# Attention over channels' heads: a projection group's products together twice a pair, scores in four banks, first weights spread over the first groups, and another order of the tail

## The edit

In the first phase the q weights alone are rounded ahead of the first product; the twelve others are loaded and rounded between the first groups, and the first four groups are worked on together, as each slice of the input arrives. In the second phase the scores by key have four banks instead of three, one of which is the projection's. A pair's 36 projection products stand in two blocks of 18, one behind the value products of step 0, the other behind those of step 4; the second score tile of a step comes behind the values; rounding of the head's low part stands at step 5 instead of 6. SP's order within a pair is not touched. The tail reads whole rows of `a` ahead, takes the last head from SBUF, and works on six groups of the last twelve up to their last input before it waits for it.

```diff
@@ project_phase
+    ROUND_WITH = {0: (6, 7), 1: (8,), 3: (9,), 4: (10, 11), 5: (12, 13), 6: (14, 15), 7: (16, 17)}
+    LOAD_WITH = {0: (7, 8, 9), 1: (10,), 2: (11,), 4: (12, 13), 5: (14, 15), 6: (16, 17)}
...
+            def first_groups():
+                for kt in range(KT):
+                    pe.wait_ge(xn_lo_done, kt + 1)
+                    pe.wait_ge(w_hi_done, kt + 1)
+                    for g in range(RING):
+                        w = w_hi[:, 0, kt, g * P:(g + 1) * P]
+                        pe.matmul(psum[:, g, :], w, xn_hi[:, 0, kt, :], start=(kt == 0), stop=False)
+                        pe.matmul(psum[:, g, :], w, xn_lo[:, 0, kt, :], start=False, stop=False)
+                for g in range(RING):
+                    for kt in range(KT):
+                        if g == 0:
+                            pe.wait_ge(w_lo_done, kt + 1)
+                        mm = pe.matmul(psum[:, g, :], w_lo[:, 0, kt, g * P:(g + 1) * P], xn_hi[:, 0, kt, :], start=False, stop=(kt == KT - 1))
+                    mm.then_inc(group_done, 1)
...
-            high_weights(0)
+            for n in range(KT):
+                high_weights(n)
             act.wait_ge(norm_done, 1)
             for kt in range(KT):
                 normalise(0, 0, kt)
-            high_weights(1)
-            high_weights(2)
...
+                        if known(unit) and unit == 0:
+                            for n in ROUND_WITH.get(g, ()):
+                                high_weights(n)
@@ attend_phase
-    RING = 3
+    SCORE_BANKS = (0, 1, 2, 7)
-    OUT_BY_STEP = (5, 4, 5, 4, 5, 4, 5, 4)
-    UNITS_BY_STEP = ((1, 1, 1),) + ((0, 1, 1),) * 6 + ((0, 1, 0),)
+    OUT_AT = (0, MT // 2)
+    UNITS_BY_STEP = ((1, 1, 1, 0),) + ((0, 0, 1, 1),) * (MT - 2) + ((0, 0, 1, 0),)
-    SUMS_AT, SUM_COPY_AT, RECIP_AT, DIVIDE_AT, HIGH_AT, LOW_AT = 1, 2, 3, 4, 6, 6
+    SUMS_AT, SUM_COPY_AT, RECIP_AT, DIVIDE_AT, HIGH_AT, LOW_AT = 1, 2, 3, 4, 5, 5
@@ tensor, pair
                 for t in range(MT):
-                    begun, early, late = units(t) if not last else ((), (), ())
-                    for unit in begun:
-                        scores_by_query(*after(p, m, u), unit)
-                    if t == 0 and not first:
-                        values(p - 1, m - 1, None, MT - 1)
+                    front, behind, late, end = units(t)
+                    maxima(front)
+                    if t == 0:
+                        if not first:
+                            values(p - 1, m - 1, None, MT - 1)
+                        if at_least(p, LAG):
+                            group(0)
+                    maxima(behind)
                     scores_by_key(p, m, t, 0)
-                    for unit in early:
...
-                        scores_by_query(*after(p, m, u), unit)
-                    if at_least(p, LAG):
...
-                        output(small, n % KT, PRODUCTS[i:i + OUT_BY_STEP[t]],
...
                     scores_by_key(p, m, t, 1)
-                    for unit in late:
-                        scores_by_query(*after(p, m, u), unit)
+                    maxima(late)
                     if t > 0:
                         values(p, m, u, t - 1)
                     if t == SUMS_AT and not first:
-                        add_up(p - 1, m - 1, (p + 1) * UNITS + sum(map(sum, UNITS_BY_STEP[:t + 1])) if not last else NP * UNITS)
+                        pe.wait_ge(exp_done, (p * MT + SUMS_AT + 1) * 4)
+                        add_up(p - 1, m - 1)
+                    if t == OUT_AT[1] and at_least(p, LAG):
+                        group(1)
+                    maxima(end)
@@ tensor, tail
+            for n in range(KT):
+                if LAST_BANKS[n] == 5:
+                    pe.wait_ge(un_done, NP)
+                output_last(n, PRODUCTS[:-3])
+            for n in range(KT):
+                output_last(n, PRODUCTS[-3:])
+            for n in range(KT, 2 * KT):
...
+                output_last(n, PRODUCTS)
```

More of the change, by code:

```diff
@@ L144, in _, with load_weights @@
                 sp.dma_start(x_raw[:, n * XP:(n + 1) * XP, :], x_v[0, :, n * XP:(n + 1) * XP, :]).then_inc(x_first_in[n], 16)
-            for n in range(3 * KT):
+            def load_weights(n):
                 src = weights[n // KT].rearrange("(p k) o -> p k o", k=KT)[:, n % KT, :]
@@ L152, in _ @@
                     sp.dma_start(raw[:, r, :], src).then_inc(raw_in[r], 16)
+            for n in range(EARLY + 2):
+                load_weights(n)
             def batch(b, last):
@@ L161, in batch @@
                             sp.dma_start(x_raw[:], x_v[bass.ds(b + 1, 1)]).then_inc(x_in, 16)
+                        if known(b) and b == 0 and half == 0:
+                            for n in LOAD_WITH.get(g, ()):
+                                load_weights(n)
                         sp.wait_ge(lo_done, (b * S.HALVES + half) * PER_HALF + g + 1)
@@ L189, in variance_product @@
                 pe.matmul(psum[:, RING + 1, 0:1], avg[:], spread[:], start=True, stop=True).then_inc(var_ps, 1)
+            def first_groups():
[12 more added lines that the diff above has]
+                    mm.then_inc(group_done, 1)
             def project(b, half, last):
                 unit = b * S.HALVES + half
-                for g in range(PER_HALF):
+                begun = known(unit) and unit == 0
+                if begun:
+                    first_groups()
+                for g in range(RING if begun else 0, PER_HALF):
                     r = g % RING
@@ L199, in project @@
                             pe.wait_ge(xn_lo_done, unit * KT + kt + 1)
-                        if known(unit) and unit == 0 and g in (0, KT, 2 * KT):
+                        if begun and g in (KT, 2 * KT):
                             pe.wait_ge(w_lo_done, g + kt + 1)
@@ L232, in _, with high_weights @@
         def _(act):
[L233 to L239, removed]
+            def high_weights(n):
+                if n < EARLY:
+                    act.wait_ge(early_in[n], 16)
+                else:
+                    act.wait_ge(raw_in[(n - EARLY) % 2], 16 * ((n - EARLY) // 2 + 1))
+                act.copy(w_hi[:, n // KT, n % KT, :], weight_rows(n)).then_inc(w_hi_done, 1)
             def normalise(unit, half, kt):
@@ L273, in _ @@
         def _(pool):
+            pool.wait_ge(norm_done, 1)
             for w in range(3):
@@ L390, in attend_phase @@
     QUARTER = P // 4
-    SUMS_AT, SUM_COPY_AT, RECIP_AT, DIVIDE_AT, HIGH_AT, LOW_AT = 1, 2, 3, 4, 6, 6
-    HALF_STEP = MT // 2 - 1
+    SUMS_AT, SUM_COPY_AT, RECIP_AT, DIVIDE_AT, HIGH_AT, LOW_AT = 1, 2, 3, 4, 5, 5
     ADDS = 2 * (MT - 1)
     GROUPS_OF = 2 * KT
-    assert sum(OUT_BY_STEP) == 6 * KT and sum(OUT_BY_STEP[:MT // 2]) == 3 * KT
     assert sum(map(sum, UNITS_BY_STEP)) == UNITS and MT == 8 and 2 * DH == P
-    assert BODY % SLOTS == 0 and BODY % V_SLOTS == 0 and (BODY * MT) % EXPS == 0 and (BODY * MT * 4) % RING == 0
-    scores = psum[:, 0:RING, :]
+    assert BODY % SLOTS == 0 and BODY % V_SLOTS == 0 and (BODY * MT) % EXPS == 0
     rows = psum[:, 3:5, :]
     heads = psum[:, 5:7, :]
-    totals = rows[:, 0, :]
     small = psum[:, 7, :]
+    totals = small
     half_of = (slice(0, DH), slice(DH, P))
@@ L435, in attend_phase @@
         a_of = [a[:, kt, :, :] for kt in range(KT)]
-        a_last = [(q, k)[kt % 2][:, kt // 2, :, 0:BANK] for kt in range(KT)]
+        a_last = [(q, k)[kt % 2][:, kt // 2, :, :] for kt in range(KT)]
+        y_last = p_all.rearrange("p i e n -> p (i e n)").rearrange("p (o h n) -> p o h n", h=2, n=BANK)
         wp_in = sem("wp_in")
@@ L466, in attend_phase @@
         x_in = [sem(f"res_in{r}") for r in range(2)]
+        x_last_in = sem("res_last_in")
+        last_done = sem("out_last_done")
+        y_last_done = sem("y_last_done")
+        y_last_out = sem("y_last_out")
         kt_done = sem("out_kt_done")
@@ L507, in units @@
             done = sum(map(sum, UNITS_BY_STEP[:t]))
-            first, second, third = UNITS_BY_STEP[t]
-            return (range(done, done + first), range(done + first, done + first + second),
-                    range(done + first + second, done + first + second + third))
+            ends = [done + sum(UNITS_BY_STEP[t][:n]) for n in range(5)]
+            return [range(a, z) for a, z in zip(ends, ends[1:])]
+        TAIL = 2 * (NP - LAG)
+        LAST = [(half, ot) for half in range(2) for ot in range(KT)]
+        LAST_BANKS = (1, 2, 3, 4, 5, 6, 0, 7, 1, 2, 3, 4)
         SETS = 3
@@ L634, in _ @@
             sp.wait_ge(s_ready, NP * MT * 4)
+            sp.wait_ge(o_out, (NP - 1) * 32)
             for kt in range(KT - 1):
-                load_a(None, B - 1, 0, kt, a_last, a_last_in)
+                sp.dma_start(f32(a_last[kt]), o_dram[:, bass.ds(((B - 1) * KT + kt) * P, P), :]
+                             .rearrange("s p n -> p s n")).then_inc(a_last_in[kt], 16)
+            gather_totals(NP - 1)
+            spread_recip(NP - 1)
+            sp.wait_ge(pv_done, NP * MT)
```

(124 more changed lines are left out.)

2 lines of the change are left out of this document (removed).

## What the kernel has to compute

```python
B, C, H, W = (8, 768, 32, 32); HEADS = 12; N = H * W   # 1024 positions, dh = 64
h = groupnorm(x, G=32, eps=1e-5)                       # no affine
q, k, v = (einsum('oc,bchw->bohw', W_, h).reshape(B, 12, 64, N) for W_ in (Wq, Wk, Wv))
attn = softmax(einsum('bhdn,bhdm->bhnm', q, k) / sqrt(64), axis=-1)
out = einsum('bhnm,bhdm->bhdn', attn, v).reshape(B, C, H, W)
return x + einsum('oc,bchw->bohw', Wp, out)
```

## Where the time went without the edit

| | us |
|---|---|
| median of 3 runs (lowest, highest) | 3687.15 (3686.24, 3688.14) |
| profiled execution, its own time | 3686.07 |
| its span | 3683.7 |
| PE busy | 3521.0 (96%) |
| POOL busy | 1847.0 (50%) |
| DVE busy | 1425.2 (39%) |
| ACT busy | 1157.7 (31%) |
| one addition on POOL (L677), mean | 2.386 |
| one maximum on DVE (L861), mean | 1.226 |
| load of one tile `a`, issue to landing, median | 4.9 |

### Its profile

The page is one execution under the profiler, slowest core; times in us unless marked ns, Lnnn a source line. Parts: engine busy times, 40 slices in busy tenths (PEclk is TensorE's granted clock), DMA queues, the critical chain, the costliest instruction groups (busy, mean ns, idle before and its releaser), DMA issues.

```text
span 3683.7 us, 51698 instructions
## 1 busy us (share of the span) xinstructions
PE 3521.0 (96%) x18656; PEld 2316.9 (63%) x18656; DVE 1425.2 (39%) x1739; ACT 1157.7 (31%) x1992; POOL 1847.0 (50%) x795
## 2 busy tenths in 40 slices
PE   4999999999999788899999999999999999999996
PEld 4898888888888644455555555555555555555545
DVE  3333323333232344444444444444444444444421
ACT  3111111121111144444443434444434444444440
POOL 3000000000000178877777777777777777777870
PEclk8999999999999899999999999999999999999998
DMA  5332342333323422244343343443433434434324
GB/s 187 116 133 103 143 145 100 134 108 142 143 97 109 152 92 93 93 143 147 111 141 119 117 150 118 140 146 115 139 110 121 149 115 140 149 116 141 113 74 167
DMA packets 262258, 466.53 MB, mean 127 GB/s; under 512 B 60960, under 2 KB 110240, under 8 KB 260768
## 3 DMA queue, kind: packets, MB, share of 16 engines
q1 hardware_dynamic: 262048, 463.76, 36.6%
HBM read 261.16 MB, written 201.72 MB: 126 GB/s over the span
## 4 chain that ended last, share of the span: by engine, by line
PE 59%; issue 2%; ACT 2%; DMA 2%; DVE 1%; POOL 0%; SPq 0%; POOLq 0%; ACTq 0%; DVEq 0%
PE psum L719 23%; PE psum L732 19%; PE psum L752 11%; PE psum L704 5%; ACT p_all L814 2%; PE psum L743 1%; DMA out<-y 1%; DVE half_max L861 1%; POOL sums L677 0%; DMA k<-k_parts 0%; DMA k<-o_parts 0%; DMA y<-in_x 0%; SPq L566 0%; POOL o L660 0%; DMA o_parts<-o_lo 0%
## 5 line engine op out<-in xcount | busy, mean ns | idle before, releaser
L677 POOL TENSOR_TENSOR sums<-sums,p_all 128x1024 f32<-128x1024 f32 x576 | 1358.9, 2386 | 205.3 <-ACT p_all L814 205.3
L861 DVE TENSOR_REDUCE half_max<-psum 128x2 f32<-128x1024 f32 x768 | 940.2, 1226 | 1270.7 <-PE psum L704 1246.8
L814 ACT ACTIVATE p_all<-psum 128x512 f32<-128x512 f32 x1536 | 834.4, 595 | 1103.2 <-PE psum L719 1094.7
L719 PE MATMUL psum<-q,k 64*128 64x512 f32 x4608 | 743.9, 427 | 52.6 <-ACT p_all L814 50.5
L732 PE MATMUL psum<-p_all,v 128*64 128x512 f32 x3072 | 743.4, 605 | 0.0
L719 PEld LDWEIGHTS psum<-q,k 64*128 64x128 f32 x4608 | 374.7, 185 | 512.8 <-issue 270.8
L685 POOL TENSOR_TENSOR wp<-sums,wp 128x1536 fp32r<-128x1536 f32 x1 | 3.5, 3456 | 1206.8 <-ACT wp L847 1206.8
L214 PE MATMUL psum<-xn_hi,w_hi 128*128 128x512 f32 x1152 | 451.3, 392 | 27.5 <-DVE stage L349 19.0
L752 PE MATMUL psum<-a,wp 128*128 128x512 f32 x1620 | 464.6, 416 | 0.0
L214 PE MATMUL psum<-xn_lo,w_hi 128*128 128x512 f32 x1152 | 450.4, 391 | 0.0
L214 PE MATMUL psum<-xn_hi,w_lo 128*128 128x512 f32 x1152 | 450.3, 391 | 0.0
(11 more groups left out here) (63 smaller groups left out, 2256.9 us busy)
## 6 DMA issues: line engine op xcount, KB each, us to landing
q_parts<-stage SPq DMA_DIRECT2D x192, 256.0 KB, 2.1
k_parts<-stage SPq DMA_DIRECT2D x192, 256.0 KB, 2.3
q<-q_parts SPq DMA_DIRECT2D x48, 1024.0 KB, 6.2
k<-k_parts SPq DMA_DIRECT2D x48, 1024.0 KB, 9.0
a<-o_parts SPq DMA_DIRECT2D x90, 512.0 KB, 4.9
v_rows<-stage SPq DMA_DIRECT2D x128, 192.0 KB, 2.1
v<-v_rows SPq DMA_DIRECT2D x48, 512.0 KB, 4.1
recip_all<-recip_rows SPq DMA_DIRECT2D x96, 256.0 KB, 3.9
```

The costliest lines, as they stand in the source:

```text
L677: pool.tensor_tensor(sums[:, m % 2, i, :], first, p_all[:, i, n, :], ALU.add).then_inc(added, 1)
L719: mm = pe.matmul(scores[:, r, :], left, right, start=(c == 0), stop=(c == 3))
L814: act.activation(p_all[:, i, (m * MT + t) % EXPS, h * BANK:(h + 1) * BANK], scores[:, r, :], ACT.Exp, scale=SCALE).then_inc(exp_done, 1)
L861: dve.tensor_reduce(half_max[:, :, t, h], of, AX.X, ALU.max, negate=True).then_inc(max_done, 1)
```

## On the chip

Faster: a run takes 2.4% less time than it did.

The kernel takes 3599.36 us (median of 4 runs, 3597.49 to 3600.93) against 3687.05 us: ratio 0.9762, 95% interval 0.9745 to 0.9779. The forecast was 3622 us.

The account below looks back on a forecast made before the run. PE, busy for 96% of the span, was taken to set the time through its idle stretches and switches between kinds of product. Start, tail, projection pairs, first seven pairs and new wait: 3687 - 18 - 27 - 65 - 18 + 63 = 3622 us, range 3580 to 3655.

Parts of the forecast that it names:

- The first seven pairs: Pairs 0 to 6, without projection: waited for a score bank; lose about 2.5 us each, down to POOL's 38: 18 less.
- Pairs with projection: 41 pairs: eight chunks become two, score halves adjacent, query tiles cost more: 1.6 us less a pair, 65 us less.
- The switch's price: On PE: four projection products take about 0.22 us extra, and the tile before them pays 0.33 instead of 0.23.
- The new wait: Every third pair: last two tiles a land near 9.7 us; PE waits about 4.5 us, 14 times: 63 us more.
- Tail: Last head taken from SBUF behind 90 ready products instead of travelling through DRAM: about 27 us less.
- Start: PE waits for four filled banks while ACT rounds all 18 weights; with the rounding spread, 18 us less.

## Review

### Why the prediction was right, and where it was not

The time, 3599 us against a forecast of 3622, lies in the stated range of 3580 to 3655, and the kernel got faster as forecast. But the largest term of the measured gain was sized at less than half, a pair's price was worked out by a reason that fell, and two further errors nearly cancelled. That the sum came so near is in part luck.

**What makes the kernel faster.** 87.7 us were gained by the medians, 85.8 by the profiled executions, which are split here. 41 us come from the first seven pairs, which have no projection and fell from 43.5 to 37.5 us each; 27 from the tail; 14 from the start. The other 41 pairs, the ones that the blocks are made for, gave only 4 us. In the first seven pairs PE had waited for a bank to write scores to; the fourth bank and the new order of work together took that wait away.

**The first seven pairs: mis-sized.** The prediction said that they waited for a score bank and would lose 2.5 us each, down to the 38 us that POOL needs: 18 us in all. These two figures don't fit each other. From the 43.5 us that such a pair took down to 38 are 5.5 us, which would have been 38 us in all, and the sum 3602 us. The floor was right and the 2.5 us was not: each pair lost 6 us, and now POOL is busy for 37.45 and PE for 37.40 of its 37.49 us. Nor does the bank's wait alone explain the gain. With the fourth bank alone these pairs took 42.6 us: the second query tile then waited 0.41 us for the maximum of the first, and the step stayed at 5.20 us. With the new order alone they took 46.1 us, since the score halves now stood together and the second waited 0.77 us for its own step's first exponent, where it had waited 0.53 us before. With both they took 38.7 us, and a step came down to 4.51 us. So in the old order the bank alone only uncovers the wait for the maximum, and the new order, which takes that wait away, needs the fourth bank.

**Pairs with projection: right net, wrong parts.** The prediction took 1.6 us off a pair, mostly because eight chunks of the projection became two and each switch costs about 0.33 us. Pairs in which no tile of the projection's input was late fell by 2.6 us, from 48.7 to 46.1, but not for that reason: with the two blocks alone, and three banks, such pairs took 50.9 us and the kernel 3864.7 us (the blocks stood between the two score halves there, not behind the values). In the kernel before, a chunk of four products lengthened a step by 0.55 us, less than its own 0.91 us, because it stood where PE waited for a bank; 36 products cost 48.7 - 43.5 = 5.2 us a pair. In the kernel after they cost 46.1 - 37.5 = 8.6 us, as much as 36 x 0.228 us and a little. By these lengths the blocks gave up 3.4 us of cover a pair, and the fourth bank and the order won 6 us: that is the 2.6 us. It is a split by subtraction; no run has the new order and four banks with the projection still in eight chunks. The switch's price is real, but small beside the cover. A score half next to its like takes 0.93 us, and with a product of another shape on one side or both 1.02 to 1.13 us. The Trainium skill, TensorEngine Tiling (Array Packing), Key Properties, says that a change of the tiling mode drains TensorE. The trace fits this with 0.1 to 0.2 us between these two cases, but it doesn't show a drain by itself: a half with its like on both sides also took 1.04 us when it came behind a wait of 0.53 us.

**The new wait: right, and priced too low.** The prediction said that in every third pair the last two tiles of the projection's input would come about 4.5 us late, 14 times, 63 us, because they stand behind the maxima and the head's store in SP's queue. There are 14 waits, of 4.7 to 6.2 us, 74.2 us in all. The landing was put 9.7 us into the pair; the prediction's own terms (issued at 3.4 us, the maxima 2 us later, 4.9 us to land) give 10.3, and in the pair shown here PE could go on at 11.0 us, as the wait behind the head's store had grown by 0.8 us. What was left out of the sum is the clock: in or right behind each wait TensorE fell to its lower level of 1.2 GHz, and in that pair six products took 2.97 us where they take 1.4 otherwise. With the head's store and these tiles sent ahead of the maxima and nothing else changed, the kernel took 3513.1 us, and pairs 7 to 47 took 91.7 us less by the profile, with the clock at 1.00 but for one stretch of 3.4 us. So the change is worth some 96 us in these pairs (2001.0 against 1905.3 us) and shows 4: what it gained there was spent on the late tiles. Two errors of the forecast nearly cancelled: 96 us gained instead of 65, and 92 us lost to the late tiles instead of 63.

**Tail: right.** Forecast 27 us less, measured 26.7. PE had stood 22.6 us for one tile of `a`; with the last head taken from SBUF and 90 products ready ahead of it, it stands 0.8 us. No run takes the changes of the tail apart.

**Start: nearly right.** Forecast 18 us less, measured 14. The wait of 19 us behind the rounding of the weights is gone, but the last two v weights are now sent behind the next batch's input; ACT waited 10.3 us for them and PE 6.9 us. The start was not taken apart by a run of its own either.

### What to carry to other kernels

Before gathering scattered work into a block, see what the pieces were covering: a piece that stands in front of a wait costs less than its own length, and the wait comes back when it leaves. When a wait is removed, look for the next one on the same step, here the wait for the maximum behind the wait for a score bank: test the two remedies alone and together before crediting either. Price a gain as the length now minus the floor, and check that the two and the gain fit. And when the consumer of a transfer is moved earlier, go through the queue that issues it: a load that needs nothing from the step's end shouldn't stand behind a transfer that does. The Trainium skill, Perfetto Trace Analysis, Optimization Strategy, says that a gap which repeats on the engine that should be full can mean that PSUM lacks room for the next tile. The trace agrees so far that PE waited for a score bank 63 times in the first seven pairs, 31.9 us in all, and no longer did with a fourth bank. The bank alone did not shorten the step, since the query tiles, which share two banks of their own, then had to wait for the maxima.

### What was not expected of the hardware

A wait of 5 us on TensorE was enough for the lower clock: the 9.0 us behind one of 5.55 us had 0.69, against 1.00 in the same window without the wait, and of the 91.7 us by which pairs 7 to 47 grew, 23 us were not waiting. Shorter waits did it too: with the blocks alone the clock fell at each of 14 waits of 3.0 to 3.5 us for `a`. With the tiles sent ahead it fell behind one wait of 1.95 us and did not at four of 2.2 to 2.5 us.

PE waits at the borders of the second phase's loop, for which the profile shows no releaser, were 1.3 us at most in the kernel before and 5.0 to 5.4 us in a kernel that differed from it only in its first seven pairs (20.9 against 3.9 us in all). No run here says what they are.
